# First tokens' normalisation, transposes and small folds of a rotary cross projection placed at the end of the ternary network ahead of it

**Profile.** The page is one execution under the profiler, slowest core; times in us unless marked ns, Lnnn a source line. Parts: engine busy times, 40 slices in busy tenths (PEclk is TensorE's granted clock), DMA queues, the critical chain, the costliest instruction groups (busy, mean ns, idle before and its releaser), DMA issues. The chain is left out here.

```text
span 762.0 us, 15744 instructions
## 1 busy us (share of the span) xinstructions
PE 681.4 (89%) x5486; PEld 460.2 (60%) x5490; DVE 584.0 (77%) x1141; ACT 422.7 (55%) x1325; POOL 384.5 (50%) x339
## 2 busy tenths in 40 slices
PE   5999699998676589999997999799899999999987
PEld 4666477687533354444344676567677776776755
DVE  4357789866889756756687898888888888889787
ACT  2456878655668322222347786256465565665575
POOL 1500675375245323434486554365666778686412
PEclk9999999999869599999998999999999999999999
DMA  6547000030000041710010000014342121211001
GB/s 190 141 134 280 1 1 3 1 99 1 0 2 1 13 130 39 245 52 2 1 42 1 3 1 1 22 44 119 97 118 62 42 63 44 63 51 36 2 1 56
DMA packets 33574, 41.95 MB, mean 55 GB/s; under 512 B 15072, under 2 KB 23264, under 8 KB 32608
## 3 DMA queue, kind: packets, MB, share of 16 engines
q1 hardware_dynamic: 33504, 41.06, 18.2%
HBM read 40.00 MB, written 1.05 MB: 54 GB/s over the span
## 5 line engine op out<-in xcount | busy, mean ns | idle before, releaser
L2367 POOL TENSOR_TENSOR ra_direct<-ra_direct,ra_crossed 128x512 f32<-128x512 f32 x64 | 81.2, 1270 | 75.1 <-DVE ra_crossed L2553 74.9
L2553 DVE SCALAR_TENSOR_TENSOR ra_crossed<-bank,ra_bias,ra_sin 64x512 f32<-64x512 f32 x128 | 96.0, 750 | 1.9
L1759 POOL TENSOR_TENSOR r_turned<-r_times_a,r_times_b 128x1024 f32<-128x1024 f32 x24 | 56.5, 2352 | 70.7 <-DVE r_times_b L1990 70.7
L782 POOL TENSOR_TENSOR c_probs<-c_probs,c_inverse 128x512 f32<-128x512 f32 x32 | 33.3, 1041 | 67.1 <-DVE c_inverse L809 67.1
L2502 ACT ACTIVATE ra_probs_t<-bank 64x256 f32<-64x256 f32 x64 | 24.2, 378 | 58.4 <-PE bank L2441 58.0
L2510 ACT ACTIVATE ra_probs<-ra_masked,ra_neg_max 128x64 f32<-128x64 f32 x128 | 42.9, 336 | 21.7 <-DVE ra_neg_max L2573 21.5
L746 ACT ACTIVATE c_probs<-bank,c_neg_max 128x128 f32<-128x128 f32 x128 | 45.5, 382 | 13.1 <-DVE c_neg_max L800 13.1
L2077 POOL TENSOR_TENSOR ra_w_lo<-ra_raw,ra_w_hi 128x768 f16<-128x768 f32 x32 | 52.7, 1647 | 0.0
L58 PE MATMUL bank<-xt_hi,ra_w_hi 128*128 128x512 f16 x128 | 49.1, 383 | 0.9 <-PEq L1701 0.9
L58 PE MATMUL bank<-xt_hi,ra_w_lo 128*128 128x512 f16 x128 | 49.0, 383 | 0.0
L58 PE MATMUL bank<-xt_lo,ra_w_hi 128*128 128x512 f16 x128 | 48.9, 382 | 0.0
(11 more groups left out here) (303 smaller groups left out, 2230.5 us busy)
## 6 DMA issues: line engine op xcount, KB each, us to landing
ra_raw<-l_attn_w_dram SPq DMA_DIRECT2D x32, 384.0 KB, 3.1
wq<-l_wq_dram SPq DMA_DIRECT2D x16, 256.0 KB, 2.9
wo<-l_wo_dram SPq DMA_DIRECT2D x16, 256.0 KB, 3.4
wkcq<-l_wkcq_dram SPq DMA_DIRECT2D x16, 192.0 KB, 3.1
ra_wo<-l_attn_wo_dram SPq DMA_DIRECT2D x1, 2048.0 KB, 10.2
wqr<-l_wqr_dram SPq DMA_DIRECT2D x16, 96.0 KB, 2.3
wkv<-l_wkv_dram SPq DMA_DIRECT2D x16, 64.0 KB, 2.7
x_res<-x_dram SPq DMA_DIRECT2D x2, 512.0 KB, 5.9
```

Of the source, the lines that this page charges most:

```text
L782: nc.gpsimd.tensor_tensor(out=probs[u][:, at, :], in0=probs[u][:, at, :], in1=inverse[u][:, at].unsqueeze(2).broadcast_to([P, HP, L]), op= ...
L1759: nc.gpsimd.tensor_tensor(out=turned[k % 3][:], in0=times_a[k % 2][:], in1=times_b[k % 2][:], op=ALU.add).then_inc(rotated, 1)
L2367: nc.gpsimd.tensor_tensor(out=direct[e][k][:], in0=direct[e][k][:], in1=crossed[k][:], op=ALU.add).then_inc(roped, 1)
L2553: ins = nc.vector.scalar_tensor_tensor(dst[out_lo:out_lo + rows].rearrange("p t (b s) -> p (t b) s", b=2), src[lo:lo + rows], bias[e][lo:l ...
```

**Old kernel.**

| what | before |
|---|---|
| median of three runs | 761.89 us |
| lowest and highest | 759.71 and 767.14 us |
| profiled execution, its own time | 764.12 us |
| profiled execution, span | 762.0 us |
| mean granted TensorE clock | 0.961 |
| TensorE busy | 681.4 us (89%) |
| VectorE busy | 584.0 us (77%) |
| ScalarE busy | 422.7 us (55%) |
| GpSimd busy | 384.5 us (50%) |

**Computes.**

```python
x = x + _L0_ffn_ref(_layernorm(x), ...)      # h = silu(q(x) @ wg) * (q(x) @ wu); rms_norm; q(h) @ wd
x = x + _L1_xattn_ref(_layernorm(x), ctx, Wq, w_kc_q, w_kc_kv, W_qr, W_kr, Wo)

# _L1_xattn_ref:
q_big = einsum('bshk,hkq->bshq', (hidden_q @ Wq.T).reshape(B, S, H, K), w_kc_q)
q_big = _apply_rope(q_big, sin_q, cos_q)
q_r = einsum('bshq,hqr->bhsr', q_big, W_qr)
k_r = einsum('bld,hdr->bhlr', kv_r, W_kr)
scores = einsum('bhsr,bhlr->bhsl', q_r, k_r)
# activation_quant of h, per token: round(h * 127 / max|h|)
```

**Patch.** The small folded products of the first four heads are made in step 8 of the ternary network in two halves, into another bank, and copied by ScalarE at the network's end. The transposes of tiles 0 to 3, their high parts and their low parts are put at the end of the network's TensorE, ScalarE and VectorE programs, into banks 3 and 4. The last tile is rounded by VectorE in place of ScalarE, and its transposes go ahead of the down product of the tile before. The statistics are regrouped. Behind the barrier the small output product comes after the first large product, and the third and fourth transposes into steps 0 and 1.

```diff
 def first_quad_steps(nc, g):
+    cleared = g.sem("r0_cleared")
+    small_bank = g.bank[0][:, 0:6 * DC].rearrange("p (w c d) -> p w c d", w=2, c=3)
...
+    def small(pe, w):
+        for e in range(2):
+            pe.wait_ge(g.r1_small[e], 16 * LOADS)
+        for c, p0, rows, h, f0 in A_PARTS:
+            at = w * (DCQ // 2) + f0
+            mm = nc.tensor.matmul(small_bank[p0:p0 + rows, w, c, :], m.wqr1[h // 2][:, h % 2, at:at + rows],
+                                  m.wkr[h // 2][:, h % 2, :], start=True, stop=True)
+        mm.then_inc(g.r1_first_done, 1)
+
+    def keep_small(act):
+        act.wait_ge(g.r1_first_done, 2)
+        act.wait_ge(cleared, 1)
+        nc.scalar.activation(m.fold_inner0[:], small_bank[:, :, 1, :], ACT.Copy)
+        for c, p0, rows, side in KEPT:
+            e = nc.scalar.activation(m.fold_outer0[p0:p0 + rows, :, c // 2, side * DC:(side + 1) * DC],
+                                     small_bank[p0:p0 + rows, :, c, :], ACT.Copy)
+        e.then_inc(g.r1_first_kept, 1)
 # ternary_steps, tensor
+            if i == TILES + 1:
+                turn_h(pe, i - 2)
             if has(i - 3):
                 down(pe, i - 3)
+            if i == TILES:
+                pe.wait_ge(silued, 2 * TILES)
+                first.small(pe, 0)
...
-            if has(i - 2):
+            if has(i - 2) and i <= TILES:
                 turn_h(pe, i - 2)
+            if i == TILES:
+                first.small(pe, 1)
...
+        pe.wait_ge(multiplied, 2 * TILES)
+        ln.transpose(pe, 0)
+        pe.wait_ge(first.kept, len(FOLDS))
+        ln.transpose(pe, 1)
 # scalar
-            if has(i - 2):
+            if has(i - 2) and i <= TILES:
                 round_h(act, i - 2)
...
+        first.keep_small(act)
+        for k in range(2):
+            ln.high(act, k)
 # vector
+    def round_last(dve):
+        t = TILES - 1
+        dve.wait_ge(scaled, t + 1)
+        nc.vector.tensor_scalar(hw[t % 2], hw[t % 2], h_scale[:, t:t + 1], ROUND, ALU.mult, ALU.add).then_inc(rounded, 1)
...
-            if i == STEPS - 1:
-                ln.scale(dve, 0)
-                dve.wait_ge(added, TILES - 1)
-                ln.count(dve, TILES - 2)
-                ln.aggregate(dve, TILES - 2)
-                ln.variance(dve, 1)
+            if i == TILES:
+                round_last(dve)
+                integers(dve, TILES - 1)
             if has(i - 3):
                 add(dve, i - 3)
...
             if i == TILES:
-                ln.count(dve, 0)
-            if i == TILES + 1:
-                dve.wait_ge(added, TILES - 2)
-                for t in range(1, TH):
+                dve.wait_ge(added, TH)
+                for t in range(TH):
                     ln.count(dve, t)
                 for t in range(TH):
                     ln.aggregate(dve, t)
                 ln.variance(dve, 0)
-                for t in (TH, TH + 1):
+            if i == TILES + 1:
+                ln.scale(dve, 0)
+                dve.wait_ge(added, TILES - 1)
+                for t in range(TH, TILES - 1):
                     ln.count(dve, t)
+                for t in range(TH, TILES - 1):
                     ln.aggregate(dve, t)
+                ln.variance(dve, 1)
+        for k in range(2):
+            ln.low(dve, k)
 # cross_project_rotary, tensor
-                if quad == 1 and e == 0:
-                    pe.wait_ge(first_kept, 1)
...
+                if k < 2:
+                    pe.wait_ge(ln.ready, 3 + k)
...
-            ln.transpose(pe, 0)
-            multiply_o(0)
-            ln.transpose(pe, 1)
-            multiply_a(0, first_bank, first_done)
             for k in range(STEPS):
                 big(k, 0)
                 if k == 0:
+                    multiply_o(0)
                     ln.transpose(pe, 2)
+                if k == 1:
+                    ln.transpose(pe, 3)
                 if k >= 2:
                     fold(k - 2)
                 big(k, 1)
-                if k == 0:
-                    ln.transpose(pe, 3)
 # scalar
-            ln.high(act, 0)
-            ln.high(act, 1)
             keep_o(0)
             ln.high(act, 2)
-            ln.high(act, 3)
-            act.wait_ge(first_done, 1)
-            copy_a(0, first_bank, first_kept)
             for k in range(STEPS):
+                if k == 1:
+                    ln.high(act, 3)
 # vector
             ln.scale(dve, 1)
-            ln.low(dve, 0)
-            ln.scale(dve, 2)
-            ln.low(dve, 1)
             dve.wait_ge(tables, 32)
             for k in range(STEPS):
                 rotate(k, 0)
                 if k == 0:
+                    ln.scale(dve, 2)
                     ln.low(dve, 2)
+                if k == 1:
                     ln.low(dve, 3)
 # build
-        g.ln1 = normalise_steps(nc, g, "ln1", groups=((0, TH), (TH, TILES - 1), (TILES - 1, TILES)),
+        g.ln1 = normalise_steps(nc, g, "ln1", banks=(3, 4, 6, 7), groups=((0, TH), (TH, TILES - 1), (TILES - 1, TILES)),
```

More of the change, by code:

```diff
@@ L1256, in gpsimd @@
     def gpsimd(pool):
-        nc.gpsimd.memset(m.fold_outer0[:], 0.0)
+        nc.gpsimd.memset(m.fold_outer0[:], 0.0).then_inc(cleared, 1)
+    def small(pe, w):
[14 more added lines that the diff above has]
+        e.then_inc(g.r1_first_kept, 1)
     def tensor(pe, k):
@@ L1277, in first_quad_steps @@
     quad.gpsimd, quad.tensor, quad.scalar, quad.vector = gpsimd, tensor, scalar, vector
+    quad.small, quad.keep_small, quad.kept = small, keep_small, kept
     return quad
@@ L1719, in cross_project_rotary @@
         a_done, a_kept = g.sem("r1_a_done"), g.sem("r1_a_kept")
-        first_done, first_kept = g.sem("r1_first_done"), g.sem("r1_first_kept")
         o_done, o_high, o_kept = g.sem("r1_o_done"), g.sem("r1_o_high"), g.sem("r1_o_kept")
@@ L1726, in cross_project_rotary @@
         g_bank = [g.bank[3 + c][:, 0:2 * DCQ].rearrange("p (w h f) -> p w h f", w=2, h=2) for c in range(CC)]
-        a_bank, first_bank = (g.bank[k][:, 0:2 * NCH * DC].rearrange("p (w c d) -> p w c d", w=2, c=NCH)
-                              for k in (5, 4))
+        a_bank = g.bank[5][:, 0:2 * NCH * DC].rearrange("p (w c d) -> p w c d", w=2, c=NCH)
         o_bank = g.bank[5][:].rearrange("p (e n) -> p e n", e=2)
@@ L1780, in _ @@
                     load_large_fold(nc, g, sp, 2 * quad + e, e)
-                sp.wait_ge(first_done, 1)
+                sp.wait_ge(g.r1_first_done, 2)
                 wait(sp, a_done, quad - 1)
@@ L1806, in multiply_g, with multiply_a @@
                 mm.then_inc(g_done, 1)
-            def multiply_a(quad, bank, done):
+            def multiply_a(quad):
                 for e in range(2):
@@ L1814, in multiply_a @@
                         at = w * HALF + f0
-                        mm = nc.tensor.matmul(bank[p0:p0 + rows, w, c, :], wqr[h // 2][:, h % 2, at:at + rows],
+                        mm = nc.tensor.matmul(a_bank[p0:p0 + rows, w, c, :], wqr[h // 2][:, h % 2, at:at + rows],
                                               wkr[h // 2][:, h % 2, :], start=True, stop=True)
-                mm.then_inc(done, 1)
+                mm.then_inc(a_done, 1)
             def multiply_o(quad):
@@ L1847, in fold @@
                 if k == 0:
-                    pe.wait_ge(first_kept, 1)
+                    pe.wait_ge(g.r1_first_kept, 1)
+                if k < 2:
+                    pe.wait_ge(ln.ready, 3 + k)
                 if unit % 2 == 0 and k % NCH == 0:
@@ L1885, in _ @@
                     if place == 3:
-                        multiply_a(quad + 1, a_bank, a_done)
+                        multiply_a(quad + 1)
                     if place == 5:
@@ L1906, in keep_g @@
                         g_bank[c], ACT.Copy).then_inc(g_hi, 1)
[L1908 to L1914, removed]
             def keep_a(quad):
@@ L1920, in keep_a @@
                     act.wait_ge(cleared, 1)
-                copy_a(quad, a_bank, a_kept)
+                v = quad % 2
+                nc.scalar.activation(fold_inner[v][:], a_bank[:, :, 1, :], ACT.Copy)
+                for c, p0, rows, side in KEPT:
+                    e = nc.scalar.activation(fold_outer[v][p0:p0 + rows, :, c // 2, side * DC:(side + 1) * DC],
+                                             a_bank[p0:p0 + rows, :, c, :], ACT.Copy)
+                e.then_inc(a_kept, 1)
             def keep_o(quad):
@@ L2659, in build_program @@
         m.fold_outer0, m.fold_inner0 = sb("fold_outer0", [P, 2, 2, P]), sb("fold_inner0", [P, 2, DC])
-        g.ln1 = normalise_steps(nc, g, "ln1", groups=((0, TH), (TH, TILES - 1), (TILES - 1, TILES)),
+        g.r1_first_done, g.r1_first_kept = (ctx.enter_context(nc.semaphore(f"r1_first_{n}")) for n in ("done", "kept"))
+        g.ln1 = normalise_steps(nc, g, "ln1", banks=(3, 4, 6, 7), groups=((0, TH), (TH, TILES - 1), (TILES - 1, TILES)),
                                 sem=lambda name: ctx.enter_context(nc.semaphore(name)))
```

**Predicted.** TensorE was taken to bound the rotary projection: 7.3 us removed before the first fold, about 2.5 back, net about 4.7, less 1.1 in the tail, about 3.6 to 4 of 762; forecast 758.0 us, between 754.0 and 762.0.

**After the run.** Change in run time: -1.2%.

The changed kernel takes 752.34 us (median of four runs, 751.46 to 755.5), the kernel before 762.79 us beside it. The ratio is 0.9884 (95% interval 0.9848 to 0.992): 1.2% faster, where 758.0 us was forecast. Two longer series on other chips gave 0.9909 (0.9875 to 0.9944) and 0.987 (0.9824 to 0.9915). Over all timed runs of both kernels the changed one is 7.8 us faster by the means (762.5 us of 99 runs, 754.7 us of 23) and 8.6 us by the medians; five runs of the kernel before, over 1.5% longer than the fastest of their series, are left out of these figures.

A forecast was written before the change was run, and what follows sets the result against it.

The forecast's parts named there:

- these three terms: TensorE behind the barrier: 2.2 us of transposes, 2.84 us of small products and a 2.23 us wait leave, 7.3 us.
- about 2.5 us come back: TensorE behind the barrier: large products now run at the low clock in place of what was removed, returning about 2.5 us.
- two subtractions behind the last addition: Network's tail: subtractions of 0.67 us, turns and copies let the block end about 1.1 us later than 262.56.
- comes off the end, nearly in full: Rotary projection, bound by TensorE from 280 on: time taken off TensorE before that shortens the kernel nearly in full.
- The small products in the tail are free: Network's tail: the moved products fall into TensorE's idle time; no time was charged for them there.
- a clock that recovers in the tail: Network's tail: denser TensorE work may bring the clock back before the barrier, another 2 us off, ending near 755.5.
- The rival of the slower side: Transposes and copies lengthen the tail by 5 us, first rotation waits for tables: about 764 us; no separate chance given.

**Why the prediction was wrong.**

Two steps failed: a term of the sum that was too large, and the step from the sum to the end of the kernel. They are told below in turn.

**What makes the kernel faster.** The main cause is on TensorE, between the end of the barrier behind the ternary network and the first fold of a turned tile in the rotary projection: this stretch fell from 17.8 us (three of four traces of the kernel before) to 11.2 to 12.5 us. Two transposes (2.1 us), 28 small products (2.8 us) and a wait of 2.23 us for ScalarE's copies of these products left TensorE's path, 7.1 us read from start to start. The prediction had the place, the direction and these three terms; it forecast 3.6 to 4 us and 758.0 us, and the kernel came to 752.34 us, a ratio of 0.9884. The wait's part is shown by itself: with ScalarE's copies put ahead in its order in the kernel before, and nothing else, the stretch fell by 2.5 us and the time by a ratio of 0.9947.

**The term that was too large: "about 2.5 us come back".** The prediction took off that much because large products would now run at half clock in place of what was removed. Measured, 0.4 to 1.7 us came back, 0.9 in the mean of four traces: 17.83 less 7.06 is 10.8 us, and the stretch took 12.5, 11.4, 11.4 and 11.2 us. The prediction had TensorE work about 4.3 us behind the barrier at half clock; that costs 2.15 us, not 2.5, and part of that was borne before too: the output product stayed behind the barrier and took 1.9 us from start to start before and in the profiled execution after, at half clock in both. Nor had all that was removed been slow: the clock rose 4.5 us behind the barrier, early in the small products, which took 2.84 us, where the same 28 took 4.10 us in a run that had them wholly at half clock, and 14 of them 1.35 us at full clock.

**The tail was charged too much.** 1.1 us was forecast for two subtractions behind the last addition. From the last multiplication to the barrier's end the kernel before took 17.0 to 17.4 us, the changed one 17.3 to 17.9 us, 0.3 us more in the mean. The prediction let the block end with VectorE's last addition; it ended 0.55 us later, with a power on GpSimd that waits for VectorE's variance. In the changed kernel that power ends before the subtractions do, so they take its place at the end of the block. The rounding on VectorE has no measurable part in it: put back on ScalarE, the tail was 17.7 us, and the kernel took 753.87 us (ratio 0.9893).

**The step that took the time out of the range: "comes off the end, nearly in full".** With both terms put right the sum is 6.2 less 0.3, or 5.9 us, and ends at 756 to 757 us, still inside the forecast range. The prediction let what leaves the stretch be all that changes at the end, and put everything else at nothing: a front that differs between executions, and the part behind the first fold. In one of four traces of the kernel before the front took 23.2 us: the clock stayed at half for 13 us, and fell again behind the wait for ScalarE. If that share holds, such executions add 1.3 us to the mean of before; none of the four traces after has one. And behind the first fold the changed kernel is 2.8 us shorter in the mean of four traces, of which the waits for a bias load in the self-attention hold about 1.4 us (8.4 us before, 7.0 us after) and the last block 0.7 us. Kernels with nothing moved across the barrier are shorter there too (476.9 us with idle products, 477.9 us with the copies put ahead, against 479.1 to 480.3), so this part is not shown to be the change's. It may be less than 2.8 us: the traces differ by 10.3 us, all timed runs by 7.8. Its cause is open.

**The small products in the tail are free, as forecast.** Without them and their copies the tail is 17.3 us and the stretch behind the barrier 11.4 us.

**The clock before the barrier.** The prediction priced a clock that recovers in the tail at another 2 us. It did recover, at 256.7 us in the profiled execution, but TensorE then stood idle for 3.77 us up to the barrier's end, and it fell again; behind the barrier it was at half for 2.7 to 5.6 us in the four traces. With ten idle products in that gap it stayed at full, but the next large fold then waited 0.98 us for its weights. Fast clock in the tail is not the cause of the gain: the kernel before with idle products had it, and took 760.86 us (ratio 0.9979). The Trainium skill, page "TensorE: Matmul & The Clock Gate", Part 1, says that a monitor sets the array's clock to one of two levels by how busy the engine has lately been. The traces show these two levels only (granted clock 0.50 and 1.00); but in the execution with the long front TensorE worked 12.9 us without a gap at half clock, which that sentence does not explain.

**The rival of the slower side did not come.** The tail was forecast to grow by 5 us there, with the first rotation late for its tables. The rotation waited 1.16 us for its table in the changed kernel, and TensorE had other work meanwhile.

**The parts do not add up.** With the small products put back behind the barrier, and the output product ahead of the first large one, the kernel took 759.9 us (ratio 0.9968, 0.9928 to 1.0008): no gain clear of noise, although the transposes stayed in the tail. With the transposes put back it took 758.72 us (ratio 0.9936, 0.9902 to 0.997). In the one trace of each the clock stayed at half for 9.3 and 8.4 us behind the barrier, twice as long as in the usual execution of the kernel before; why is open, and both traces are of executions slower than their median.

**What to carry to other kernels.**

Price work that is taken out of a slow-clock stretch at the clock that each piece had, read from the windows around that piece; count as coming back only the half-clock time that the work left behind had not borne before. Take several traces of both kernels before a sum of rows is believed: here one stretch differed by 5 us between executions of the same kernel. Look for waits that are only an engine's own program order: six copies put ahead of two others on an idle engine gave 0.5%. Once the front of a stage is cleared, look at the loads next: the version with the next weights issued ahead of the barrier, the output product in the tail and idle products up to the barrier took 749.96 us, ratio 0.9812.

**What the runs showed of the hardware.**

TensorE's clock can fall several times in a front that mixes fp32 products with waits: with idle products ahead of the barrier of the kernel before it fell three times, at 261.5, 268.3 and 275.1 us, and the stretch took 20.8 us in place of 17.8. In the changed kernel the clock fell in or just behind an idle time of 3.6 to 3.9 us at the barrier. With idle products up to near the barrier, and an idle time of 1.72 us, it stayed full across it; with the output product there in their place, and an idle time of 2.87 us, it did so too.

The barrier between two blocks took 1.6 to 1.7 us from the end of the last engine's work to the first product behind it in every trace, whether GpSimd, VectorE or TensorE ended last.
